# A routed FFN behind cross-attention: its second bias added on TensorE, its weight subtraction in four pieces, and ScalarE's order exchanged

## The chip, the cores and the metric

The kernel runs on one core of a Trainium2 chip, in one launch. The metric is the device time in microseconds of a whole execution; the median of three runs counts.

## What is computed

Two blocks in a row, on x of 2 x 1024 tokens with 256 features, all in float32:

```python
x = x + xattn(layernorm(x), ctx, mask, Wq, Wkv, Wproj, bproj)   # 16 heads, 154 keys, softmax with one added zero logit
x = x + ffn(layernorm(x), router_w, w1, b1, w2, b2)

def ffn(x, ...):                                   # N = 2048 tokens, E = 8 experts, D = 256, F = 1024
    logits = x_flat @ router_w.T
    chosen_e, chosen_p = argmax(softmax(logits)), max(softmax(logits))
    pos = (place of the token in its expert's queue); kept = pos < C        # C = 384
    buf[chosen_e, pos] = x_flat * kept
    h = gelu(einsum('ecd,edf->ecf', buf, w1) + b1, approximate=False)
    eo = einsum('ecf,efd->ecd', h, w2) + b2
    y = eo[chosen_e, pos] * (chosen_p * kept)
```

b2 has the shape (8, 256). The change touches how it is added, how w2 is made ready, and some orders.

## The kernel before, in words

Matmuls need more precision than one pass of the reduced format (fp32r) gives, so each operand is split: hi is a ScalarE copy into the format, lo is the difference x - hi. A product is then three matmuls: hi x hi, hi x lo, lo x hi.

**Attention** works on four chunks of 512 tokens. Its order is written out by hand: `schedule()` places every step (scores, values, scan, divide, fold, route and so on) into numbered slots, 21 per chunk, by the tables SCANS_AT, VALUES_AT, DIVIDE_AT and their like. All engines walk through the same list, each doing its own part. SyncE (SP) issues the loads and stores in an order of its own: `store_rows(c)` writes the finished rows of a chunk (to a scratch `rows` and to the output), `maxima(c)` copies nmT, the negated maxima, into the q tiles. The attention's own tiles are in a scope that is closed before the expert stage opens its tiles in the same memory.

**Routing** finds which rows belong to which of 8 experts x 3 tiles of 128 places. Each expert has one to three tiles with tokens in them. `tiles_code` holds their number, and TensorE branches on it: a hidden phase is 384 wide (CAP) with three tiles, otherwise 256 wide, and a result of a tile that holds nothing is skipped.

**An expert** e goes over the engines like this, with every weight tile double buffered (slot s = e % 2):
- GpSimd (`gather`) fetches its three row tiles xg by indirect DMA, two experts ahead; (`low2`) makes w2_lo of expert e + 1 by one subtraction of 2048 elements a partition (L705) once ScalarE has made w2_hi; and stores the three result tiles by indirect DMA (L725).
- VectorE (`normalise`, L1556) makes gn of expert e + 1 from xg. In `lows` it makes h_lo (L1589) for each of the 8 chunks of 128 hidden features, and after every second chunk a quarter of w1_lo of expert e + 1 (`low1`, L1510). For each of three tiles it then adds b2 to the PSUM result (L1577, into the tile y1), multiplies by the gate and adds the residual (L1581, xg <- y1, xg). After tile 0 comes `turned`, gT_lo of expert e + 1 (L1563).
- TensorE does `hidden` for 8 chunks (L1016, 6 matmuls each) into 4 PSUM banks, `result` for tile 0 (L1028, 24 matmuls), `turn` (the transposes of gn for expert e + 1, L1006), and `result` for tiles 1 and 2.
- ScalarE (`gelus`) runs two gelus per chunk: into h32 (L1230), of which there are two tiles, and into h_hi (L1231). Then come `turned` (gT_hi, L1204), w2_hi of expert e + 1 (`high2`, L1237) and w1_hi of expert e + 2 (`high1`, L1234).

So a gelu into h32 waits for the h_lo two chunks back, and TensorE, four PSUM banks ahead, waits for the gelus. b2 is loaded once, broadcast over 128 partitions (1 MB, L562), after the first expert's rows have landed; VectorE waits for it ahead of expert 0. SyncE issues the loads of w1 and w2 of expert 2 and on behind it.

Of the kernel before, what the change touches and what calls it, by code (L numbers as in the profile page):

```python
# [14 lines left out]
P = 128  # L15
# [26 lines left out]
SCANS_AT = ([0, 0, 0, 1, 1, 2, 3, 4, 4, 5, 6, 8, 8, 9, 11, 13, 14, 14, 15, 15],  # L42
            [0, 0, 2, 2, 4, 4, 5, 5, 6, 7, 8, 8, 9, 10, 12, 13, 14, 14, 16, 17],
            [0, 1, 2, 3, 4, 4, 5, 6, 6, 7, 7, 8, 9, 10, 12, 13, 14, 15, 16, 17])
VALUES_AT = ([4, 8, 10, 14, 18, 20],
            [7, 7, 10, 14, 20, 20],
            [5, 8, 10, 14, 19, 20],
            [7, 9, 9, 16, 19, 20])
DIVIDE_AT = ([10, 14, 14],
            [11, 13, 14],  # L50
            [11, 14, 14],
            [11, 13, 13])
LAST_DIVIDE_AT = ([20, 21, 22],
            [21, 21, 22],
            [20, 20, 21])
# [12 lines left out]
PLACE_AT = (64, 68, 80)  # L68
SLOT_AT = (71, 73, 84)
# [157 lines left out]
def build(nc, x, ctx, mask, wq, wkv, wproj, bproj, router, w1, b1, w2, b2, out):  # L227
# [26 lines left out]
    FAR = float(2 * NTOK)  # L254

# [13 lines left out]
    with ExitStack() as stack:  # L269
# [24 lines left out]
        more = sb("more", [1, 1], I32)  # L294
        w1_sb = [sb("w1_sb0", [P, KC, F])]
# [19 lines left out]
        b1_sb = sa("b1_sb", [E * FC, P])  # L315
        headsel = sa("headsel", [P, HH])
# [54 lines left out]

        spare = negm[:, :, :].rearrange("p t m -> p (t m)")
# [17 lines left out]
        b2_sb = sb("b2_sb", [P, E, D])  # L390
# [6 lines left out]
        y1 = sb("y1", [P, JT, D])  # L397
# [29 lines left out]
        h_full, h_made, y_read, y_made = sem("h_full"), sem("h_made"), sem("y_read"), sem("y_made")  # L427
# [32 lines left out]
        def _(sp):  # L460
# [71 lines left out]
            load_x(3)  # L532
            for stage, c in STAGES:
# [37 lines left out]
        def _(pool):  # L571
# [3 lines left out]
            def make_consts():  # L575
# [15 lines left out]
                steps.up(p.tensor_copy(identb[:, :], ident[:, :]))  # L591
                steps.settle()
# [19 lines left out]
            def make_late_consts():  # L612
# [12 lines left out]
                steps.up(p.memset(xr[:, :, D + 2:ROW], 0.0))  # L625
                steps.settle()
# [91 lines left out]
            for e in range(E):  # L718
# [4 lines left out]
                for j in range(JT):  # L723
                    pool.wait_ge(y_made, JT * (e + 1) + j + 1)
# [7 lines left out]
        def _(pe):  # L732
# [900 lines left out]
```

## Time and profile before

| | us |
|---|---|
| median of 3 runs | 362.68 |
| lowest and highest | 359.42, 365.46 |
| the profiled execution's own time | 363.72 |
| its span, first to last instruction | 361.9 |
| mean granted TensorE clock | 0.919 of full |

The page gives TensorE 299.8 us of busy time (83% of the span), VectorE 265.5 (73%), ScalarE 173.3 (48%) and GpSimd 141.3 (39%). These are means over stages with different limits: up to 41 us loads and the first projections, 41 to 202 attention, 202 to 218 routing and the first gathers, then the experts. Busy times of consecutive matmuls overlap, so durations of a stretch are read from starts.

### The profile page before, as it was taken

To read this page: it belongs to the slowest core of one execution; us is meant where nothing else is said; L and a number is where in the kernel's file an instruction comes from. 1 tells how busy PE (TensorE), PEld (TensorE's weight loads), DVE (VectorE), ACT (ScalarE), POOL (GpSimd) and SP (SyncE) were. 2 spreads that over 40 slices of the span, in tenths; PEclk is the share of its full clock that TensorE was granted. 3 is DMA by queue.
4 is the path that set the end of the run, shared out by engine and by line. 5 is a ranking of instruction groups with operands and counts; after the bars stand their busy time and mean duration, and the time that the engine had idled before them with its cause. 6 is when DMAs were issued, how large, how long until landed. Compare 5 with 4: busy or idle time off the path is not lost.

```text
span 361.9 us, 5476 instructions
## 1 busy us (share of the span) xinstructions
PE 299.8 (83%) x1805; PEld 213.3 (59%) x1819; DVE 265.5 (73%) x621; ACT 173.3 (48%) x307; POOL 141.3 (39%) x152
## 2 busy tenths in 40 slices
PE   3898799899999899969977217969899989999760
PEld 2445344446455455535535217959799979999760
DVE  6879677759973886667686635795969796979960
ACT  5363244434354424524561222855575857676540
POOL 7899006000410010000103084084848684846443
PEclk9999999999999999989997555987989989999895
DMA  8828694024713560030045339645353645521000
GB/s 222 250 59 232 183 239 162 1 57 122 184 27 119 166 127 1 14 109 2 0 146 204 119 68 310 204 142 176 115 169 116 220 145 161 165 44 37 4 16 11
DMA packets 33076, 43.84 MB, mean 121 GB/s; under 512 B 6267, under 2 KB 24183, under 8 KB 32913
## 3 DMA queue, kind: packets, MB, share of 16 engines
q1 hardware_dynamic: 30737, 38.26, 35.6%
q0 software_dynamic: 2304, 5.14, 5.3%
q8 instruction: 19, 0.31, 0.4%
q14 instruction: 16, 0.13, 0.1%
HBM read 32.24 MB, written 12.22 MB: 123 GB/s over the span
## 4 chain that ended last, share of the span: by engine, by line
PE 58%; DVE 14%; issue 13%; DMA 6%; ACT 4%; SPq 3%; POOL 1%; DVEq 0%; POOLq 0%; ACTq 0%
PE bank L1028 12%; PE bank L1016 9%; PE bank L879 4%; PE bank L858 4%; PE bank L882 4%; PE bank L907 4%; PE bank L855 4%; PE bank L818 3%; PE bank L819 3%; DMA qs<-q_dram 2%; PE bank L897 2%; PE bank L862 2%; PE bank L763 2%; DVE y L1577 2%; DVE ot L1354 2%
## 5 line engine op out<-in xcount | busy, mean ns | idle before, releaser
L1130 ACT ACTIVATE pt<-bank 128x512 f32<-128x512 f32 x80 | 46.9, 597 | 67.1 <-PE bank L858 55.8
L1333 DVE TENSOR_REDUCE mx<-bank 128x4 f32<-128x512 f32 x64 | 41.7, 681 | 11.0 <-PE bank L819 10.4
L1230 ACT ACTIVATE h<-bank,b1T 128x256 f32<-128x256 f32 (+1 forms) x64 | 33.6, 525 | 33.5 <-DVE h_lo L1589 19.3
L705 POOL TENSOR_TENSOR w_lo<-w_sb,w_hi 128x2048 fp32r<-128x2048 f32 x7 | 32.2, 4607 | 41.0 <-ACT w_hi L1237 41.0
L670 POOL TENSOR_SCALAR var<-xr 128x1 f32<-128x1 f32 (+1 forms) x7 | 1.8, 260 | 118.1 <-DVE xr L1377 118.1
L1016 PE MATMUL bank<-gT_hi,w_hi 128*128 128x256 f32 (+1 forms) x128 | 32.7, 341 | 13.7 <-ACT h_hi L1231 10.4
L1028 PE MATMUL bank<-w_hi,h_hi 128*128 128x256 f32 x136 | 40.0, 294 | 0.1
L858 PE MATMUL bank<-qs,ks_main 128*128 128x512 f32 x64 | 37.3, 594 | 2.4 <-DMA qs<-q_dram 1.9
L1028 PE MATMUL bank<-w_lo,h_hi 128*128 128x256 f32 x136 | 39.0, 287 | 0.0
L1028 PE MATMUL bank<-w_hi,h_lo 128*128 128x256 f32 x136 | 38.9, 286 | 0.0
L1581 DVE SCALAR_TENSOR_TENSOR xg<-y,xg 128x256 f32<-128x256 f32 x24 | 37.8, 1574 | 0.8
L712 POOL DMA_INDIRECT xg<-rows,tok_load x24 | 31.3, 1303 | 16.5 <-DVE tok_load L1493 9.5
L1589 DVE TENSOR_TENSOR h_lo<-h,h_hi 128x256 fp32r<-128x256 f32 (+1 forms) x64 | 29.5, 471 | 8.6 <-ACT h_hi L1231 7.8
L819 PE MATMUL bank<-kd_hi,q_hi 128*128 128x512 f32 x64 | 35.0, 583 | 0.0
L1231 ACT ACTIVATE h_hi<-bank,b1T 128x256 fp32r<-128x256 f32 (+1 forms) x64 | 33.7, 526 | 0.0
L1016 PEld LDWEIGHTS bank<-gT_hi,w_hi 128*128 128x128 f32 x128 | 23.6, 215 | 16.0 <-ACT h_hi L1231 12.0
L1016 PE MATMUL bank<-gT_lo,w_hi 128*128 128x256 f32 (+1 forms) x128 | 31.6, 332 | 0.0
L1016 PE MATMUL bank<-gT_hi,w_lo 128*128 128x256 f32 (+1 forms) x128 | 31.5, 331 | 0.0
L725 POOL DMA_INDIRECT out_dram<-xg,tok_store x24 | 27.1, 1127 | 10.5 <-DVE xg L1581 6.7
L855 PE MATMUL bank<-maskT,identb 128*128 128x512 bf16 x66 | 25.7, 389 | 3.1 <-issue 3.1
L1028 PEld LDWEIGHTS bank<-w_hi,h_hi 128*128 128x128 f32 x136 | 26.5, 195 | 0.9 <-DVE h_lo L1589 0.7
L818 PE MATMUL bank<-negm,identb 128*128 128x512 bf16 x64 | 24.9, 389 | 2.3 <-DVE mx L1333 1.6
(171 smaller groups left out, 662.5 us busy)
## 6 DMA issues: line engine op xcount, KB each, us to landing
w_sb<-in_L_ffn_w_dram SPq DMA_DIRECT2D x16, 1024.0 KB, 5.8
qs<-q_dram SPq DMA_DIRECT2D x12, 512.0 KB, 7.0
rows<-xr SPq DMA_DIRECT2D x4, 520.0 KB, 3.0
xr<-in_x_dram SPq DMA_DIRECT2D x4, 512.0 KB, 5.5
q_dram<-q_hi SPq DMA_DIRECT2D x4, 512.0 KB, 2.9
q_dram<-q_lo SPq DMA_DIRECT2D x4, 512.0 KB, 3.6
out_dram<-xr SPq DMA_DIRECT2D x4, 512.0 KB, 4.2
b_sb<-in_L_ffn_b_dram SPq DMA_DIRECT2D x1, 1024.0 KB, 7.2
```

The costliest lines, as they stand in the source:

```text
L705: p.tensor_tensor(w2_lo[e % 2][:, :, :], w2_sb[e % 2][:, :, :], w2_hi[e % 2][:, :, :].bitcast(F32), ALU.subtract).then_inc(w2lo_made, 1)
L818: mm(ps[:, :], identb[:, :], m_, start=True, stop=False)
L819: ins = mm(ps[:, :], q_hi[c % 2][:, half, tok_], kd_hi[:, half, 4 * h4:4 * h4 + 4, 0:P], start=False, stop=True)
L855: mm(ps[:, :], identb[:, :], maskT[c % 2][:, 0 if a is not None else 1, :], start=True, stop=False)
L858: ins = mm(ps[:, :], ks_main[b][:, g, a, :], qs[c % 2][:, g, :], start=False, stop=True)
L1016: ins = mm(ps[:, 0:width], w_[s][:, k, chunk], g_[:, s, k, 0:width], start=(n == 0), stop=(n == 3 * KC - 1))
L1028: ins = mm(ps[:, 0:D], h_[:, f, tile_], w_[s][:, f, :], start=(n == 0), stop=(n == 3 * FC - 1))
L1130: a.activation(pt[:, n % UN, :], st_bank[n % 2][:, :], ACT.Exp, scale=SCALE).then_inc(exp_done, 1)
L1230: a.activation(h32[:, f % 2, 0:width], h_bank[f % 4][:, 0:width], ACT.Gelu, bias=b_)
L1231: a.activation(h_hi[:, f, 0:width], h_bank[f % 4][:, 0:width], ACT.Gelu, bias=b_).then_inc(h_made, 1)
L1333: v.tensor_reduce(mx[:, t, 4 * u:4 * u + 4], scan_bank(c, n)[:, :].rearrange("p (h m) -> p h m", h=4), AX_X, ALU.max).then_inc(scan_read, 1)
L1581: v.scalar_tensor_tensor(out=r[:, 0:D], in0=y1[:, j, :], scalar=r[:, D + 2:D + 3], in1=r[:, 0:D], op0=ALU.mult, op1=ALU.add).then_inc(y_ma ...
```

## The change

**b2.** Three small loads put its 8 rows into partitions 0, 32 and 64 on, into an attention tile (`ot`) that isn't in use yet. GpSimd splits them in `make_late_consts` into three bf16 parts whose sum is b2 (`b2_parts`, 72 partitions; the unused ones zero), and makes `b2_row`, which holds a one for expert e in column e in each of the three groups. Every `result` then begins with a bf16 matmul of b2_row's column e, broadcast to 128 columns, with b2_parts. VectorE's b2 addition and the tile y1 are gone, and L1581 reads PSUM. VectorE's first divide waits for the third signal of the constants, since it writes `ot`. The 1 MB load goes, and with it SyncE's waits in front of it.

**w2_lo** is made in four pieces of 512 elements, and result 0 waits for each as it needs it. **h32** has four tiles. **ScalarE** makes w2_hi ahead of gT_hi. **SyncE** copies nmT ahead of the row stores. The tables of slots are shifted by a slot or so in many places. Several counts that were started above zero are now counted from zero, with the same meaning.

```diff
-SCANS_AT = ([0, 0, 0, 1, 1, 2, 3, 4, 4, 5, 6, 8, 8, 9, 11, 13, 14, 14, 15, 15],
+SCANS_AT = ([0, 0, 1, 1, 2, 2, 3, 4, 5, 5, 6, 8, 8, 9, 11, 13, 13, 15, 16, 16],
...
-VALUES_AT = ([4, 8, 10, 14, 18, 20],
+VALUES_AT = ([4, 8, 10, 15, 18, 20],
...
-STATS_AT = (7, 5)
+STATS_AT = (6, 5)
-TURN_AT = (13, 19)
+TURN_AT = (12, 18)
-MASK_AT = (21, 22)
+MASK_AT = (22, 23)
...
+    HB = 4
+    B2R = 2 * RP + E
...
+        b2_left = ot[0:B2R, 0, 0:D]
...
-        h32 = sb("h32", [P, 2, CAP])
+        h32 = sb("h32", [P, HB, CAP])
...
             load_x(3)
+            sp.wait_ge(consts_made, 1)
+            for part_ in range(3):
+                sp.dma_start(ot[RP * part_:RP * part_ + E, 0, 0:D], b2).then_inc(l_b2, 16)
...
                 if stage == "mix":
-                    if c:
-                        store_rows(c - 1)
-                    else:
+                    if c == 0:
                         load_w1(0, 0)
                         load_w2(0, 0)
                     if c < NCH - 1:
                         maxima(c + 1)
+                    if c:
+                        store_rows(c - 1)
...
-            sp.wait_ge(tok_made, 1)
-            sp.wait_ge(l_first[JT - 1], 16)
-            sp.dma_start(b2_sb[:, :, :], b2.rearrange("(a e) d -> a e d", a=1).to_broadcast([P, E, D])).then_inc(l_b2, 16)
             for e in range(2, E):
                 sp.wait_ge(w1lo_made, (e - 1) * 4)
                 load_w1(e, e % 2)
-                sp.wait_ge(w2lo_made, e - 1)
+                sp.wait_ge(w2lo_made, (e - 1) * 4)
                 load_w2(e, e % 2)
...
+                steps.up(p.memset(b2_row[:, :], 0.0))
+                pool.wait_ge(l_b2, 48)
+                steps.up(p.tensor_copy(b2_parts[:, :], b2_left))
+                steps.settle()
+                for part_ in range(3):
+                    rows_ = slice(RP * part_, RP * part_ + E)
+                    steps.up(p.tensor_copy(b2_row[rows_, :], ident[rows_, rows_]))
+                    steps.settle()
+                steps.up(p.tensor_tensor(b2_left, b2_left, b2_parts[:, :], ALU.subtract))
+                steps.settle()
+                steps.up(p.tensor_copy(b2_mid[:, :], b2_left))
+                steps.settle()
+                steps.up(p.tensor_copy(b2_parts[RP:RP + E, :], b2_mid[RP:RP + E, :]))
+                steps.settle()
+                steps.up(p.tensor_tensor(b2_left, b2_left, b2_mid[:, :], ALU.subtract))
+                steps.settle()
+                steps.up(p.tensor_copy(b2_parts[2 * RP:B2R, :], ot[2 * RP:B2R, 0, 0:D]))
...
-                p.tensor_tensor(w2_lo[e % 2][:, :, :], w2_sb[e % 2][:, :, :], w2_hi[e % 2][:, :, :].bitcast(F32),
-                                ALU.subtract).then_inc(w2lo_made, 1)
+                for n in range(4):
+                    fs = slice(n * FC // 4, (n + 1) * FC // 4)
+                    p.tensor_tensor(w2_lo[e % 2][:, fs, :], w2_sb[e % 2][:, fs, :], w2_hi[e % 2][:, fs, :].bitcast(F32),
+                                    ALU.subtract).then_inc(w2lo_made, 1)
...
             def result(e, s, j):
+                mm(ps[:, 0:D], b2_row[:, e:e + 1].to_broadcast([B2R, P]), b2_parts[:, :], start=True, stop=False)
                 for f in range(FC):
                     if j == 0:
-                        pe.wait_ge(hlo_made, e * FC + (f + 3))
+                        pe.wait_ge(hlo_made, e * FC + (f + 1))
+                        pe.wait_ge(w2lo_made, e * 4 + f // 2 + 1)
...
                 with act.Else():
                     gelus(e, CAP - P)
                 if e + 1 < E:
-                    turned(e + 1, 1 - s)
                     act.wait_ge(l_w2[1 - s], 16 * ((e + 1) // 2 + 1))
                     for j in range(JT):
                         if e:
                             act.wait_ge(y_full[j], e)
                     high2(1 - s)
+                    turned(e + 1, 1 - s)
...
-                    act.wait_ge(hlo_made, e * FC + (f + 1))
+                    if e * FC + f >= HB:
+                        act.wait_ge(hlo_made, e * FC + f + 1 - HB)
...
                 if n == 0:
                     if t0 == 0:
                         dve.wait_ge(pv_done, 3 * hf + 3)
+                    if hf == 0:
+                        dve.wait_ge(consts_made, 3)
...
-                    v.tensor_tensor(y1[:, j, :], y_bank[(JT * s + j) % 2][:, 0:D], b2_sb[:, e, :], ALU.add).then_inc(y_read, 1)
-                    v.scalar_tensor_tensor(out=r[:, 0:D], in0=y1[:, j, :], scalar=r[:, D + 2:D + 3], in1=r[:, 0:D],
+                    v.scalar_tensor_tensor(out=r[:, 0:D], in0=y_bank[(JT * e + j) % 2][:, 0:D], scalar=r[:, D + 2:D + 3], in1=r[:, 0:D],
                                            op0=ALU.mult, op1=ALU.add).then_inc(y_made, 1)
...
-            dve.wait_ge(l_b2, 16)
```

## Rows read from the trace of the kernel before

**Rows 1.** Windows of three stretches: busy us by engine, then clock, DMA share, GB/s.

```profile
41.00:202.00 161.00, 148.15 (x828) 78.25 (x842) 116.61 (x330) 67.11 (x124) 18.93 (x31) 0.96 0.35 101
218.00:361.90 143.90, 120.06 (x834) 117.22 (x834) 107.97 (x177) 83.76 (x155) 81.66 (x49) 0.89 0.40 127
340.00:346.00 6.00, 5.28 (x32) 5.07 (x30) 5.33 (x3) 2.30 (x6) 5.54 (x3) 0.72 0.01 3
```

**Rows 2.** Chain of waits, end of expert 3: start, us, what.

```profile
287.92 0.43 DVE y L1577
288.42 4.03 issue
...
296.02 3.91 PE bank L1016 x12
```

**Rows 3.** Timelines of GpSimd and VectorE, the same place: start, us.

```profile
287.62 4.62 POOL L705 TENSOR_TENSOR w_lo<-w_sb,w_hi 128x2048 fp32r<-128x2048 f32 x1 [2.44 <-ACT w_hi L1237]
...
288.38 4.14 DVE L1581 SCALAR_TENSOR_TENSOR xg<-y,xg 128x256 f32<-128x256 f32 x1
...
292.89 0.49 DVE L1581 SCALAR_TENSOR_TENSOR xg<-y,xg 128x256 f32<-128x256 f32 x1
```

**Rows 4.** Chain of waits: TensorE in experts 0 and 5, end of 7.

```profile
232.12 2.86 PE bank L1028 x24
...
309.14 8.45 PE bank L1016 x48
317.59 2.85 PE bank L1028 x24
320.44 0.66 PE bank L1006 x6
...
351.03 0.43 DVE y L1577
```

**Rows 5.** Timeline of TensorE, hidden phases of experts 6 and 7.

```profile
326.63 0.40 PE L1016 MATMUL bank<-gT_hi,w_hi 128*128 128x256 f32 x2
326.87 0.39 PE L1016 MATMUL bank<-gT_lo,w_hi 128*128 128x256 f32 x2
...
339.24 0.50 PE L1016 MATMUL bank<-gT_hi,w_hi 128*128 128x256 f32 x2 [1.99 <-DVE y L1577]
```

**Rows 6.** Groups by form, 215 to 362 us: count, busy us, mean ns, idle before.

```profile
L1028 PE MATMUL bank<-w_hi,h_hi 128*128 128x256 f32 x136 | 40.0, 294 | 0.1
...
L1230 ACT ACTIVATE h<-bank,b1T 128x384 f32<-128x384 f32 x24 | 14.2, 592 | 11.2 <-DVE h_lo L1589 8.4 <-PE bank L1016 2.7
```

**Rows 7.** Timeline of TensorE in expert 0.

```profile
226.60 0.50 PE L1016 MATMUL bank<-gT_hi,w_hi 128*128 128x256 f32 x2 [0.91 <-ACT h_hi L1231]
```

**Rows 8.** Timelines of SyncE and TensorE at the last chunk boundary.

```profile
154.02 1.88 SPq L505 DMA_DIRECT2D qs<-nmT  x2
...
158.31 0.38 PE L855 MATMUL bank<-maskT,identb 128*128 128x512 bf16 x1 [3.08 <-issue]
```

**Rows 9.** Chain, third gather; tile xg, landing from 212 and from 216 to 222.

```profile
212.31 3.65 DMA xg<-rows,tok_load
...
DMA to landing us min/median/max: 2.8/6.2/8.2
...
DMA to landing us min/median/max: 6.6/7.8/8.2
```

**Rows 10.** Chain of waits in the first stage.

```profile
12.64 4.72 DMA k_dram<-k_lo
```

**Rows 11.** Timeline of GpSimd: first store of expert 0, last gather for expert 3.

```profile
239.46 1.04 POOL L725 DMA_INDIRECT out_dram<-xg,tok_store  x1
...
247.15 1.35 POOL L712 DMA_INDIRECT xg<-rows,tok_load  x1 [0.30 <-issue]
```

**Rows 12.** Timelines of GpSimd and VectorE in the first stage.

```profile
10.32 1.62 POOL L634 TENSOR_SCALAR negm<-mask_sb 128x512 bf16<-128x512 uint8 x1 [0.87 <-DMA mask_sb<-in_mask_BxSxS_bk_dram]
10.84 1.54 DVE L1311 TENSOR_TENSOR kd_hi<-k_hi,headsel 128x1280 fp32r<-128x1280 f32 x1
```

More of the change, by code:

```diff
@@ L294, in build @@
         more = sb("more", [1, 1], I32)
+        b2_parts = sb("b2_parts", [2 * RP + E, D], BF16)
+        b2_row = sb("b2_row", [2 * RP + E, E], BF16)
         w1_sb = [sb("w1_sb0", [P, KC, F])]
@@ L1020, in result, with hidden_all @@
             def result(e, s, j):
-                ps = y_bank[(JT * s + j) % 2]
+                ps = y_bank[(JT * e + j) % 2]
                 tile_ = slice(j * P, (j + 1) * P)
-                n = 0
+                mm(ps[:, 0:D], b2_row[:, e:e + 1].to_broadcast([B2R, P]), b2_parts[:, :], start=True, stop=False)
                 for f in range(FC):
                     if j == 0:
-                        pe.wait_ge(hlo_made, e * FC + (f + 3))
-                    for h_, w_ in ((h_hi, w2_hi), (h_hi, w2_lo), (h_lo, w2_hi)):
-                        ins = mm(ps[:, 0:D], h_[:, f, tile_], w_[s][:, f, :], start=(n == 0), stop=(n == 3 * FC - 1))
-                        n += 1
+                        pe.wait_ge(hlo_made, e * FC + (f + 1))
+                        pe.wait_ge(w2lo_made, e * 4 + f // 2 + 1)
+                    for n, (h_, w_) in enumerate(((h_hi, w2_hi), (h_hi, w2_lo), (h_lo, w2_hi))):
+                        ins = mm(ps[:, 0:D], h_[:, f, tile_], w_[s][:, f, :], start=False, stop=(f == FC - 1 and n == 2))
                 ins.then_inc(y_full[j], 1)
+            def hidden_all(e, s, width):
+                for f in range(FC):
+                    if e * FC + f >= 4:
+                        pe.wait_ge(h_made, e * FC + f - 3)
+                    hidden(s, f, width)
             def expert(e):
@@ L1035, in expert @@
                 tiles = (tiles_code >> (e * 2)) & 3
-                pe.wait_ge(gTlo_made, (e + 2) * len(TURNS))
+                pe.wait_ge(gTlo_made, (e + 1) * len(TURNS))
                 pe.wait_ge(w1lo_made, (e + 1) * 4)
                 with pe.If(tiles > JT - 2):
-                    for f in range(FC):
-                        pe.wait_ge(h_made, e * FC + (f + 1))
-                        hidden(s, f, CAP)
+                    hidden_all(e, s, CAP)
                 with pe.Else():
-                    for f in range(FC):
-                        pe.wait_ge(h_made, e * FC + (f + 1))
-                        hidden(s, f, CAP - P)
-                pe.wait_ge(w2lo_made, e + 1)
-                pe.wait_ge(y_read, e * JT + 1)
+                    hidden_all(e, s, CAP - P)
+                if e:
+                    pe.wait_ge(y_made, JT * e - 1)
                 result(e, s, 0)
@@ L1056, in expert @@
                         pe.sem_inc(y_full[j], 1)
+            pe.wait_ge(consts_made, 3)
             pe.wait_ge(tok_made, 1)
@@ L1513, in low2 @@
                 dve.wait_ge(w2hi_made, n)
-                v.tensor_tensor(w2_lo[s][:, :, :], w2_sb[s][:, :, :], w2_hi[s][:, :, :].bitcast(F32), ALU.subtract).then_inc(w2lo_made, 1)
+                for q in range(4):
+                    fs = slice(q * FC // 4, (q + 1) * FC // 4)
+                    v.tensor_tensor(w2_lo[s][:, fs, :], w2_sb[s][:, fs, :], w2_hi[s][:, fs, :].bitcast(F32), ALU.subtract).then_inc(w2lo_made, 1)
             for b in range(B):
@@ L1587, in lows @@
                 for f in range(FC):
-                    dve.wait_ge(h_made, e * FC + (f + 5))
-                    v.tensor_tensor(h_lo[:, f, 0:width], h32[:, f % 2, 0:width], h_hi[:, f, 0:width].bitcast(F32),
+                    dve.wait_ge(h_made, e * FC + f + 1)
+                    v.tensor_tensor(h_lo[:, f, 0:width], h32[:, f % HB, 0:width], h_hi[:, f, 0:width].bitcast(F32),
                                     ALU.subtract).then_inc(hlo_made, 1)
```

54 lines of the change are left out of this document (25 added, 29 removed).

## The prediction

> **What bounds the kernel now.** I read the windows by stage first. From 41 to 202 us TensorE is busy 148.15 of 161 us: attention is bound by TensorE, and an edit elsewhere can win there at most the 12.9 us that TensorE stands idle. From 218 us, in the eight experts, TensorE is busy 120.06 of 143.9 us at a granted clock of 0.89, with VectorE at 107.97, ScalarE at 83.76 and GpSimd at 81.66 us [rows 1]. So no other engine is full there, yet TensorE has gaps and is slowed besides. The chain of waits says where the gaps come from: after the y of tile 1 at 287.92 stand 4.03 us of "issue", then gn, and only at 296.02 does TensorE's hidden phase resume, at half speed (12 matmuls take 3.91 us) [rows 2]. The timeline turns the "issue" into a culprit: the fused multiply-add at L1581, which takes 0.49 us at 292.89, takes 4.14 us at 288.38, and it ends just after GpSimd's w2 subtraction (287.62, 4.62 us) does. The b2 addition at 287.92, which reads PSUM and one SBUF tile, takes 0.43 us under the same subtraction [rows 2, 3]. That pair is the evidence of the case: VectorE's instruction with two SBUF inputs waits for GpSimd's, and the one with PSUM as an input does not. While VectorE waits, h_lo isn't made, ScalarE has only two h32 tiles, and TensorE runs out of PSUM banks.
>
> **The experts' sizes.** 24 of the gelus are 384 wide, so three experts have the wide form, which goes with three result tiles; 136 matmuls of each of three kinds are 17 results of 8 [rows 6]. That leaves 8 results for five narrow experts: experts 0, 1 and 3 have two, and 6 and 7 one; 2, 4 and 5 are the wide ones. Expert 5 shows what one costs when nothing is late: 8.45 us hidden, 2.85 per result, 0.66 for the turn, and the next expert's hidden phase starts at 326.63, 17.5 us after 309.14 [rows 4, 5]. Narrow matmuls come in pairs 0.24 us apart, so 48 take 5.7 us [rows 5].
>
> **Term 1, the stall of experts 1 to 5.** L1577 goes, and L1581 reads PSUM. Its nearest row is L1577 itself under the subtraction, 0.43 us, and I take that [rows 2]; the bound on the bad side is the 4.14 us of today [rows 3]. ScalarE now makes w2_hi before it waits for the turned tiles, about when TensorE is in result 0, so the subtraction starts some 2 us earlier, comes in four pieces of about 1.2 us (4.62 over 4, plus a fixed part), and is mostly over when gn, which reads SBUF, follows the last y. The four h32 tiles let ScalarE run three chunks ahead of VectorE, about 2 us, which covers what is left. Then TensorE sets the pace: two narrow experts at 5.7 + 2 x 2.85 + 0.66 = 12.05, three wide ones at 17.65, 77.0 us. Added are 13 bias matmuls of 256 columns, at the 0.12 us that one result matmul takes (2.85 / 24) [rows 4]: 1.6 us; if their weights, one column spread over 128, don't load behind the matmul before, up to the 0.294 us of one L1028 matmul's busy time, 3.8 us [rows 6]. Sum 78.6. Before, it is 91.65 us from the end of result 1 of expert 0 (232.12 + 2.86) to 326.63 [rows 4, 5]. Gain 13.0.
>
> **Term 2, experts 6 and 7 and the end.** Expert 6: 5.7 + 2.85 + 0.12 + 0.66 = 9.3, then the 1.99 us that TensorE waits for the turned tiles stay, since nothing covers them in a one-tile expert [rows 5]. That is 11.3 against 12.6 (326.63 to 339.24). Expert 7: the clock of 0.72 between 340 and 346 [rows 1], where TensorE had just been idle, means about 3.4 us at the lower level, 1.7 us lost; I leave it in, as that gap stays. So 5.7 + 2.85 + 0.12 + 1.7 = 10.4 against 11.8 (339.24 to 351.03) [rows 4, 5]. The b2 addition at the end, 0.43, goes [rows 4]. Gain 1.3 + 1.4 + 0.4 = 3.1.
>
> **Term 3, expert 0.** Its VectorE waits for the broadcast b2 load; TensorE has 0.91 us of idle from it [rows 7]. Gain 0.9, bounds 0 and 0.9.
>
> **Term 4, the maxima's store.** At the last chunk boundary SyncE issues rows and output stores of 1 MB just ahead of the two small copies of nmT at 154.02, and TensorE stands until 158.31 [rows 8]. The change puts the copies first. A quick transfer here lands in 2.8 us [rows 9]; so 4.3 could fall by 0 to 1.5. I take 1.0. The stores then go out later, and nobody waits for them until the gathers, 50 us on.
>
> **Term 5, the first gathers.** This one costs. SyncE used to wait for the slots and for the first gathered rows before it issued b2 and the next weights. Those waits are gone, so the 1 MB load of w1 for expert 2 leaves as soon as w1_lo of expert 0 is made, and runs beside expert 0's three gathers, on which TensorE waits. The last landed after 3.65 us; the gathers issued beside such loads took 6.6 to 8.2, median 7.8 [rows 9]. Those had up to three loads beside them, this one has one: I take half the difference, 2.0, bounds 0 and 4.5.
>
> **Term 6, the start.** SyncE issues three more small loads of b2 ahead of the key copies, and GpSimd clears one more tile before its first signal. The chain runs through k_dram at 12.64, and SyncE is on it [rows 10]. I take 0.4 lost, between 0 and 1.3. Splitting b2 into three parts is eleven small GpSimd instructions, in a stretch where GpSimd has nothing due; VectorE's first divide now waits for them, and 7 us of work (L705 of [rows 3] scaled down to 256 elements and 72 partitions, a fixed part each; an estimate) is done before it. If it weren't, each us late would be a us lost there.
>
> **The shifted slots** (scans, values, divides, folds) reorder work on a TensorE that is nearly full. Value 0, bounds 3 either way, which is a quarter of the 12.9 us idle.
>
> **Sum.** 13.0 + 3.1 + 0.9 + 1.0 - 2.0 - 0.4 = 15.6 us; 361.9 - 15.6 = 346.3 us of span. The profiled execution took 363.72, 1.8 more than its span, so 348.1; it stands 1.0 above the median of the three runs, 362.68. That gives 347.
>
> **Rivals.** *GpSimd gets behind (353 to 356).* Three stores and three gathers take it from 239.46 to 248.50, 9.0 us [rows 11]; with the subtraction, 5.0 in pieces, that is 14.0 per expert, more than the 12.05 of TensorE in a narrow one. So the subtraction behind expert 0 and expert 3 slides about 2 us late, into the start of the next hidden phase, where h_lo and w1_lo have two SBUF inputs. If each piece blocks one of them, VectorE loses up to 3 us more than the four h32 tiles cover, in two or three experts: 6 to 9 us. Against it: a two-input multiply of kd_hi, started at 10.84 within a GpSimd instruction of 10.32 to 11.94, took 1.54 us for 1280 elements, no longer than its elements need [rows 12]; and wide experts give GpSimd 5 us back. The Trainium skill (SBUF — State Buffer, "SBUF: two separate sides") has it that a VectorE instruction with two SBUF inputs and a GpSimd one that reads SBUF exclude each other for the whole instruction. The 4.14 us row agrees, the 1.54 us row does not; by the rule the sum would be this rival's, by the second row the forecast's.
>
> *Load beside the first gathers at its full price, or TensorE at half clock for longer (350 to 352).* 4.5 in place of 2.0, and another 1 to 2 us for a clock that falls in gaps I don't foresee.
>
> *The slots help (341 to 344).* Three us from the order in attention, and the gathers untouched.
>
> *The new L1581 waits all the same (358).* Then it meets the earlier subtraction at y of tile 0, and with it the turned tiles: about 2.5 us late in three narrow two-tile experts, 3.5 in expert 6. That is 11 us of the gain lost. The change would not do what it says. Row 287.92 speaks against it [rows 2].
>
> *Slower (371).* w2_hi now stands in front of the turned tiles in ScalarE's queue, with its wait for the w2 load. If the load lands late, the turned tiles and with them the next hidden phase wait. It decides once the load lands over 2 us after the last gelu; at 3.5 us late in all seven experts, 24 us are lost against the forecast. A load takes a few us and is issued behind the subtraction two experts back, over ten us earlier, which is why I give it little.
>
> **How the numbers follow.** Forecast 0.56, GpSimd behind 0.17, gathers or clock 0.08, slots help 0.10, new L1581 waits 0.06, slower 0.03. Two per cent, 7.3 us, is about what a measurement of this kernel can tell from no change; that line lies at 355.4. Faster is the forecast, the gathers, the slots and most of the first rival, 0.88; within 2% the rest of it and the waiting L1581, 0.09; slower 0.03. The range goes from 339 (slots help, cheap gathers, a clock that stays up in expert 7) to 356 (GpSimd behind, bias matmuls at their upper price).
>
> **What would show it.** Every L1581 near 0.5 us, none over 1.3. The subtraction in 28 pieces, starting before y of tile 0. Two-tile narrow experts of 12 to 12.5 us, wide ones of 18. No TensorE wait on h_hi over 1 us. The clock at 1.0 from 228 us to expert 7. The third gather landing later than 3.65 us. I am wrong if gn, h_lo or w1_lo take over 1 us in several experts, if the experts keep their lengths though L1581 is short, or if attention ends more than 3 us off 202.

## The result, and the profile after

| | before | after |
|---|---|---|
| median of the runs, us | 361.19 (4 runs, 359.42 to 365.46) | 343.28 (4 runs, 341.62 to 344.05) |
| profiled execution, us (span) | 363.72 (361.9) | 341.62 (339.9) |
| TensorE's mean granted clock | 0.919 | 0.945 |

The ratio after to before is 0.951, interval 0.944 to 0.959: 17.9 us less by the medians, where 15.6 were forecast (347 us, range 339 to 356). All ratios here leave disturbed runs out; medians are of all runs. The two profiled executions differ by 22.0 us, more than the medians do; where the other 4 come from is one of the questions below.

The windows of after answer to [rows 1] (busy us by engine, TensorE, its weight loads, VectorE, ScalarE, GpSimd; then clock, DMA share, GB/s); the last one is the wait ahead of expert 7.

```profile
41.00:202.00 161.00, 146.85 (x851) 77.25 (x850) 119.42 (x348) 68.30 (x125) 19.35 (x31) 0.96 0.37 105
218.00:339.90 121.90, 109.24 (x842) 107.88 (x840) 69.94 (x150) 84.17 (x154) 80.85 (x68) 0.96 0.42 130
318.00:324.00 6.00, 3.81 (x32) 3.57 (x31) 2.99 (x8) 3.36 (x9) 5.54 (x5) 1.00 0.02 4
```

In the expert stage VectorE fell from 107.97 to 69.94 us busy. TensorE fell from 120.06 to 109.24 without having less to do: busy time times clock is 106.9 and 104.9, so about 9 of the 10.8 us were work that a lower clock had stretched (0.89, now 0.96). The chain at the end of expert 3 answers to [rows 2]:

```profile
266.29 0.13 PE bank L1049
266.41 2.85 PE bank L1055 x24
269.27 0.66 PE bank L1032 x6
269.92 0.11 PE bank L1049
270.03 2.88 PE bank L1055 x24
272.91 3.16 PE bank L1042 x18
```

There is nothing but TensorE in it: bias matmul, result, turn, bias matmul, result, and the next hidden phase without a gap, 18 matmuls in 3.16 us where [rows 2] had 12 in 3.91. GpSimd and VectorE at the same place, as in [rows 3]:

```profile
269.44 5.06 POOL L730 TENSOR_TENSOR w_lo<-w_sb,w_hi 128x512 fp32r<-128x512 f32 x4
...
269.31 0.48 DVE L1612 SCALAR_TENSOR_TENSOR xg<-bank,xg 128x256 f32<-128x256 f32 x1 [0.95 <-PE bank L1055]
270.37 1.02 DVE L1597 TENSOR_TENSOR gT_lo<-bank,gT_hi 128x512 fp32r<-128x512 f32 x2 [0.58 <-ACT gT_hi L1234]
272.95 0.88 DVE L1612 SCALAR_TENSOR_TENSOR xg<-bank,xg 128x256 f32<-128x256 f32 x2 [1.56 <-PE bank L1055]
275.89 0.43 DVE L1590 TENSOR_SCALAR gn<-xg 128x256 f32<-128x256 f32 x1 [2.06 <-DMA xg<-rows,tok_load]
```

This is the reading to take home. The subtraction is as long as before (5.06 us in four pieces), and all that VectorE does from 269.44 to 274.50 has PSUM as an input: y, the turned tiles, y again. The first instruction with SBUF inputs alone, gn, comes at 275.89. The change didn't make the conflict smaller, it took everything that can conflict out of that stretch. The place is not as clean everywhere. The last y here ends at 273.83, before the subtraction does (274.50); it is its own late rows that keep gn away until 275.89. In expert 0 gn starts while the last piece still runs (to 231.54), and its three take 1.24 us where 1.06 is usual:

```profile
226.50 5.04 POOL L730 TENSOR_TENSOR w_lo<-w_sb,w_hi 128x512 fp32r<-128x512 f32 x4 [8.17 <-ACT w_hi L1268]
...
231.11 1.24 DVE L1590 TENSOR_SCALAR gn<-xg 128x256 f32<-128x256 f32 x3
```

TensorE through the experts, as in [rows 4]:

```profile
223.78 2.85 PE bank L1055 x24
...
230.28 5.69 PE bank L1042 x48
...
308.98 5.69 PE bank L1042 x48
...
320.50 5.96 PE bank L1042 x48
...
326.59 2.86 PE bank L1055 x24
...
329.47 0.50 DVE xg L1612
```

Experts 1 to 5 take 308.98 - 230.28 = 78.7 us (91.65 before). The wait ahead of expert 7 and the groups of matmuls, gelus and y answer to [rows 5, 6]:

```profile
320.50 0.51 PE L1042 MATMUL bank<-gT_hi,w_hi 128*128 128x256 f32 x2 [2.19 <-DVE xg L1612]
```

```profile
L1055 PE MATMUL bank<-w_hi,h_hi 128*128 128x256 f32 x136 | 39.8, 293 | 0.0
...
L1261 ACT ACTIVATE h<-bank,b1T 128x384 f32<-128x384 f32 x24 | 14.0, 583 | 7.7 <-PE bank L1042 7.7
...
L1612 DVE SCALAR_TENSOR_TENSOR xg<-bank,xg 128x256 f32<-128x256 f32 x24 | 11.1, 482 | 24.4 <-PE bank L1055 24.3
...
L1049 PE MATMUL bank<-b_parts,b_row 72*128 72x256 bf16 x17 | 4.8, 281 | 0.0
```

The gelus waited for h_lo before; now they wait for TensorE's banks alone. The 24 multiply-adds fell from 37.8 us (1574 ns each) to 11.1. The last chunk boundary, SyncE's issues and then TensorE, as in [rows 8]:

```profile
151.65 1.34 SPq L509 DMA_DIRECT2D qs<-nmT  x2
153.03 0.44 SPq L514 DMA_DIRECT2D rows<-xr  x1
```

```profile
154.66 0.38 PE L880 MATMUL bank<-maskT,identb 128*128 128x512 bf16 x1 [1.81 <-issue]
```

The stall is 1.81 us where it was 3.08. And the first gather, GpSimd and then VectorE, beside [rows 9]:

```profile
203.86 3.47 POOL L737 DMA_INDIRECT xg<-rows,tok_load  x1 [9.48 <-DVE tok_load L1525]
207.63 1.00 POOL L737 DMA_INDIRECT xg<-rows,tok_load  x1 [0.30 <-issue]
```

```profile
203.66 2.47 DVE L1542 TENSOR_TENSOR w_lo<-w_sb,w_hi 128x512 fp32r<-128x512 f32 x4
```

The first gather takes 3.47 us on GpSimd and the next six 1.00 each; VectorE's w1_lo subtractions run beside the first. That is not the whole condition: VectorE's four subtractions for w2_lo of expert 0, as long (2.49 us from 214.97), run beside the eighth and the ninth gather, which take 1.06 (215.46) and 1.50 us (216.82). From tok_load (202.76) to the first hidden phase (215.50) it is 12.74 us; before, 12.32.

**Where the 22.0 us of the two profiles are.** Attention up to tok_load 3.4 (206.15, now 202.76); first gathers -0.4; expert 0 1.7 (16.5, now 14.8); experts 1 to 5 12.95; experts 6, 7 and the stores 4.35 (35.3, now 30.9).

### The profile page after: what moved, and what is told of

It reads as the page before. It is cut to its first block, busy times and chain, and to the rows that moved or that the text cites. A ratio compares the mean times of both kernels' runs of the same rounds, so it can differ in the third digit from the quotient of the medians.

```text
span 339.9 us, 5559 instructions
## 1 busy us (share of the span) xinstructions
PE 289.9 (85%) x1836; PEld 205.1 (60%) x1836; DVE 231.3 (68%) x600; ACT 174.6 (51%) x307; POOL 148.2 (44%) x184
## 4 chain that ended last, share of the span: by engine, by line
PE 77%; DVE 12%; DMA 3%; issue 3%; ACT 2%; POOL 1%; SPq 0%; DVEq 0%; POOLq 0%; ACTq 0%
PE bank L1042 17%; PE bank L1055 14%; PE bank L880 5%; PE bank L904 5%; PE bank L907 4%; PE bank L932 4%; PE bank L843 4%; PE bank L844 4%; PE bank L883 4%; PE bank L788 3%; PE bank L922 2%; DMA xg<-rows,tok_load 2%; PE bank L887 2%; DVE ot L1386 2%; PE bank L1032 2%
## 5 line engine op out<-in xcount | busy, mean ns | idle before, releaser
L1261 ACT ACTIVATE h<-bank,b1T 128x256 f32<-128x256 f32 (+1 forms) x64 | 34.5, 539 | 23.7 <-PE bank L1042 23.6
L730 POOL TENSOR_TENSOR w_lo<-w_sb,w_hi 128x512 fp32r<-128x512 f32 x28 | 35.2, 1291 | 20.5 <-ACT w_hi L1268 20.4
L1620 DVE TENSOR_TENSOR h_lo<-h,h_hi 128x256 fp32r<-128x256 f32 (+1 forms) x64 | 29.7, 472 | 10.8 <-ACT h_hi L1262 9.6
L737 POOL DMA_INDIRECT xg<-rows,tok_load x24 | 29.3, 1222 | 16.5 <-DVE tok_load L1525 9.5
L880 PE MATMUL bank<-maskT,identb 128*128 128x512 bf16 x80 | 30.7, 384 | 3.6 <-issue 2.1
L750 POOL DMA_INDIRECT out_dram<-xg,tok_store x24 | 28.0, 1167 | 10.4 <-issue 6.2
L1042 PE MATMUL bank<-gT_hi,w_hi 128*128 128x256 f32 (+1 forms) x128 | 29.5, 313 | 3.5 <-DVE xg L1612 2.2
L1042 PE MATMUL bank<-gT_lo,w_hi 128*128 128x256 f32 (+1 forms) x128 | 29.2, 311 | 0.0
L1042 PE MATMUL bank<-gT_hi,w_lo 128*128 128x256 f32 (+1 forms) x128 | 29.1, 309 | 0.0
L1612 DVE SCALAR_TENSOR_TENSOR xg<-bank,xg 128x256 f32<-128x256 f32 x24 | 11.1, 482 | 24.4 <-PE bank L1055 24.3
L1055 PEld LDWEIGHTS bank<-w_hi,h_lo 128*128 128x128 f32 x136 | 25.7, 189 | 0.0
L1055 PEld LDWEIGHTS bank<-w_lo,h_hi 128*128 128x128 f32 x136 | 25.7, 189 | 0.0
```

Source lines behind the costliest of these rows:

```text
L730: p.tensor_tensor(w2_lo[e % 2][:, fs, :], w2_sb[e % 2][:, fs, :], w2_hi[e % 2][:, fs, :].bitcast(F32), ALU.subtract).then_inc(w2lo_made, 1)
L737: p.indirect_dma_start(xg[:, j, :], None, rows, bass.IndirectOffsetOnAxis(ap=tok_load[:, j:j + 1], axis=0), bounds_check=NTOK - 1, oob_is_ ...
L880: mm(ps[:, :], identb[:, :], maskT[c % 2][:, 0 if a is not None else 1, :], start=True, stop=False)
L1042: ins = mm(ps[:, 0:width], w_[s][:, k, chunk], g_[:, s, k, 0:width], start=(n == 0), stop=(n == 3 * KC - 1))
L1261: a.activation(h32[:, f % HB, 0:width], h_bank[f % 4][:, 0:width], ACT.Gelu, bias=b_)
L1620: v.tensor_tensor(h_lo[:, f, 0:width], h32[:, f % HB, 0:width], h_hi[:, f, 0:width].bitcast(F32), ALU.subtract).then_inc(hlo_made, 1)
```

## The experiments

Each kernel is the kernel after with the named edits undone or added. The first four shared a chip and its runs of before (median 361.58), the next four another (363.57), the last four a third (361.55).

**1. y through SBUF again, all else new** (sbuf_new).

```diff
...
+ v.tensor_copy(y1[:, j, :], y_bank[(JT * e + j) % 2][:, 0:D]).then_inc(y_read, 1)
+ dve.wait_ge(y_read, JT * e + j + 1)
- v.scalar_tensor_tensor(out=r[:, 0:D], in0=y_bank[(JT * e + j) % 2][:, 0:D], ...
+ v.scalar_tensor_tensor(out=r[:, 0:D], in0=y1[:, j, :], ...
```

> The changed kernel, but VectorE first copies y from PSUM into y1 and the multiply-add then reads y1 and xg, both in SBUF; the bias matmul, the four pieces, the new ScalarE order and four h32 tiles stay. Theory A, the PSUM input is what frees the multiply-add: it meets the pieces of w2_lo at tile 0 and tile 1 in the narrow experts, single ones take 1.2 to 5 us, and the kernel is 5 to 11 us slower than the changed one (348 to 354). Theory B, the earlier and finer subtraction alone does it: multiply-adds stay under 1.3 us and the kernel is within 2 us of the changed one.

Measured: 355.06 us, ratio 0.979 (0.967 to 0.992); experts 1 to 5 88.25 us (231.24 to 319.49). GpSimd and VectorE at the y of tile 1 of expert 1:

```profile
244.76 5.04 POOL L731 TENSOR_TENSOR w_lo<-w_sb,w_hi 128x512 fp32r<-128x512 f32 x4
```

```profile
243.69 0.43 DVE L1615 COPY y<-bank 128x256 f32<-128x256 f32 x1 [1.56 <-PE bank L1056]
244.15 5.94 DVE L1617 SCALAR_TENSOR_TENSOR xg<-y,xg 128x256 f32<-128x256 f32 x1
250.02 0.42 DVE L1615 COPY y<-bank 128x256 f32<-128x256 f32 x1
```

The copy takes 0.43 us, the same sum with y in SBUF 5.94, and it ends when all four pieces have. Two more took 5.00 and 5.71 us (experts 2 and 4). But the other nine multiply-adds that met the pieces, in experts 0, 3, 5 and 6, took 0.94 to 1.36 us: there VectorE came in behind one piece. GpSimd and VectorE in expert 0:

```profile
227.50 5.22 POOL L731 TENSOR_TENSOR w_lo<-w_sb,w_hi 128x512 fp32r<-128x512 f32 x4 [8.14 <-ACT w_hi L1269]
```

```profile
228.12 0.94 DVE L1617 SCALAR_TENSOR_TENSOR xg<-y,xg 128x256 f32<-128x256 f32 x1
```

In those four experts GpSimd had stood waiting for w2_hi ahead of its first piece, in the other three it had not. Whether that decides, no run shows.

**2. y from PSUM, the old arrangement around it** (psum_old): one subtraction, the turned tiles ahead of w2_hi on ScalarE, two h32 tiles.

```diff
+ turned(e + 1, 1 - s)
  act.wait_ge(l_w2[1 - s], 16 * ((e + 1) // 2 + 1))
  ...
  high2(1 - s)
- turned(e + 1, 1 - s)
...
- for n in range(4):            # four tensor_tensor of FC // 4
+ p.tensor_tensor(w2_lo[e % 2][:, :, :], w2_sb[e % 2][:, :, :], ...
...
- HB = 4
+ HB = 2
```

> The changed kernel with the PSUM input and the bias matmul kept, but the subtraction in one piece, gT_hi ahead of w2_hi in ScalarE's order, and two h32 tiles, as before. Theory A alone (the input decides, the rest is trimming): multiply-adds of 0.5 us and at most 3 us slower than the changed kernel. Theory C (the wait only moves to the next instruction that reads SBUF): the multiply-adds take 0.5 us, but the first gn behind them takes 3 to 4 us, and the kernel is 9 to 12 us slower than the changed one (352 to 355).

Measured: 351.22 us, ratio 0.969 (0.961 to 0.977). Experts 1 to 5 take 85.0 us (231.61 to 316.61). The multiply-add is down to 0.48 us, but the wait is still there, one instruction further on (GpSimd, VectorE):

```profile
231.36 4.61 POOL L728 TENSOR_TENSOR w_lo<-w_sb,w_hi 128x2048 fp32r<-128x2048 f32 x1 [10.07 <-ACT w_hi L1266]
...
328.68 4.58 POOL L728 TENSOR_TENSOR w_lo<-w_sb,w_hi 128x2048 fp32r<-128x2048 f32 x1 [5.95 <-ACT w_hi L1266]
```

```profile
231.81 0.88 DVE L1608 SCALAR_TENSOR_TENSOR xg<-bank,xg 128x256 f32<-128x256 f32 x2 [1.56 <-PE bank L1053]
232.60 4.18 DVE L1586 TENSOR_SCALAR gn<-xg 128x256 f32<-128x256 f32 x3
...
330.09 3.78 DVE L1616 TENSOR_TENSOR h_lo<-h,h_hi 128x256 fp32r<-128x256 f32 x2 [1.73 <-ACT h_hi L1260]
```

Three gn take 4.18 us (1.2 at 0.41 each), two h_lo 3.78 (0.75 elsewhere). gn has one SBUF tile as input, h_lo two; both waited for the end of the subtraction.

**3. Both undone, the bias matmul kept** (sbuf_old: the edits of 1 and 2).

> Both undone: y1 in SBUF, and the subtraction in one piece, the old ScalarE order and two h32 tiles; the bias matmul stays, in place of the addition a copy. All theories: the expert stage is that of the kernel before, the multiply-adds at tile 1 take 4.1 us, and the time is 12 to 15 us above the changed kernel's (355 to 358). Beside the run with the PSUM input and the rest old it tells what the input alone is worth: A says 9 us or more, C says under 2.

Measured: 358.74 us, ratio 0.988 (0.978 to 0.999); six multiply-adds of 4.0 us and one of 4.74 are back. With 1 and 2 this makes the square, in us of the medians:

| | old arrangement | new arrangement |
|---|---|---|
| y through SBUF | 358.7 | 355.1 |
| y from PSUM | 351.2 | 343.3 |

PSUM alone is worth 7.5, the arrangement alone 3.7, both 15.4: 4.2 us belong to neither by itself. (343.3 was measured on another chip than the other three; experiment 4, on theirs, gives the same 343.3.) The runs of sbuf_new lie between 352.3 and 362.2 us, so its corner and the 4.2 are good to a few us only. The traces are firmer. From the first hidden matmul of expert 1 to that of expert 6, sbuf_old takes 89.65 us, sbuf_new 88.25, psum_old 85.01 and the kernel after 78.69: 4.6 for PSUM alone, 1.4 for the arrangement alone, 11.0 for both, so 4.9 belong to neither by itself.

**4. One subtraction in place of four** (one_piece).

> The changed kernel with the subtraction in one piece again, nothing else. If the pieces matter because VectorE gets the port between them: gn takes up to 2 us more where it meets the subtraction (experts 0 and 3), result 0 of the next expert waits for the whole w2_lo only if GpSimd is late, and the time is 0 to 3 us above the changed kernel's. If what counts is only that it starts earlier: no difference.

Measured: 343.31 us, ratio 0.947 (0.938 to 0.957); experts 1 to 5 78.69 us. In this kernel, where next to nothing of VectorE's meets the subtraction, the pieces do nothing.

**5. The old order on ScalarE alone** (order_back): `turned(e + 1, 1 - s)` ahead of the waits and of `high2`, as in 2.

> The changed kernel with gT_hi ahead of w2_hi in ScalarE's order again. The subtraction then starts about 2.5 us later, at the y of tile 1, and its pieces meet gn and the first h_lo of the next expert. If the start of the subtraction is what counts: gn or h_lo of 1 us and more in narrow experts and 2 to 5 us in all. If four pieces and four h32 tiles cover it: within 1 us.

Measured: 346.37 us, ratio 0.955 (0.946 to 0.965), 2.5 us above experiment 6 on the same chip. The intervals of the two ratios overlap; the traces tell them apart, with 80.1 us for experts 1 to 5 here and 79.0 there. GpSimd and VectorE at the end of expert 0:

```profile
231.90 5.13 POOL L730 TENSOR_TENSOR w_lo<-w_sb,w_hi 128x512 fp32r<-128x512 f32 x4 [11.62 <-ACT w_hi L1268]
```

```profile
233.14 4.04 DVE L1590 TENSOR_SCALAR gn<-xg 128x256 f32<-128x256 f32 x3
```

The subtraction starts 0.45 us ahead of the last y of expert 0 (232.35), and gn meets it; in the kernel after it starts at 226.50, 3.8 us ahead of the end of expert 0's last result (230.28). So it is the early start, from the order on ScalarE, that clears the way. One by one, the three gn take 1.45, 1.38 and 1.37 us, and each ends just behind a piece (the last three end at 234.44, 235.74 and 237.03): VectorE comes in between pieces, and its next instruction waits for the next piece.

Beside experiment 2 this run says more. The two differ only in the pieces and in the number of h32 tiles, and experts 1 to 5 take 85.0 us there and 80.1 here. So with the old order on ScalarE, the pieces and the four tiles together cover 4.9 of the 6.3 us that the old arrangement costs. In expert 1 one sees what the tiles do: ScalarE waits for h_lo 2.68 us there (at 237.21) and 1.08 here (at 237.61), and TensorE waits 2.07 us for h_hi there (238.10) and doesn't here. How the 4.9 split between pieces and tiles, no run shows.

**6. Two h32 tiles** (hb2: `HB = 2`).

> The changed kernel with two h32 tiles again. In the changed kernel gn waits for late gathers in experts 1 and 4 (1.7 and 2.1 us of VectorE's idle time) and TensorE doesn't feel it. If the four tiles are the cover: ScalarE waits for h_lo in those experts, TensorE for 1 to 2 us in each, and the time is 1 to 4 us higher. If there is slack anyway: within 1 us.

Measured: 343.91 us, ratio 0.952 (0.943 to 0.961); experts 1 to 5 78.95 us against 78.70. With the new order the third and fourth tile cover at most 0.3 us.

**7. The old slots of attention** (slots_back: the tables from SCANS_AT to SLOT_AT as before).

> The changed kernel with the slot tables of before. In the profiles, tok_load is made 3.4 us earlier in the changed kernel (202.76 against 206.15), of which the shifted slots or the order of the nmT copies must be the cause. If the slots: tok_load 2 to 3.5 us later, the time 2 to 3.5 us higher. If the nmT order: no difference.

Measured: 343.98 us, ratio 0.951 (0.944 to 0.959), tok_load at 205.42.

**8. The old order of SyncE at the chunk boundaries** (sp_back).

```diff
- if c == 0:
-     load_w1(0, 0)
-     load_w2(0, 0)
- if c < NCH - 1:
-     maxima(c + 1)
  if c:
      store_rows(c - 1)
+ else:
+     load_w1(0, 0)
+     load_w2(0, 0)
+ if c < NCH - 1:
+     maxima(c + 1)
```

> The changed kernel with the row stores ahead of the copies of nmT in SyncE's order again. The forecast put 1.0 us on it (0 to 1.5). If it is the stores in front of the copies that held TensorE for 3.08 us at the last chunk boundary: that wait is back, and tok_load 1 to 3 us later. If not: no wait there and the time the same.

Measured: 342.94 us, ratio 0.946 (0.939 to 0.953), tok_load at 206.37. Neither 7 nor 8 can be told from the kernel after by its time, and tok_load spreads by itself: in eight profiles whose code is the same up to there it lies between 202.36 and 206.44. The traces say why. Two windows behind the last chunk boundary, of hb2 and then of guard (experiment 10), whose code is that of the kernel after up to this point:

```profile
156.00:160.00 4.00, 3.37 (x15) 2.07 (x13) 3.52 (x19) 1.84 (x4) 0.00 (x0) 1.00 0.45 152
160.00:164.00 4.00, 3.49 (x23) 1.74 (x23) 3.54 (x20) 1.45 (x3) 0.00 (x0) 1.00 0.00 0
```

```profile
156.00:160.00 4.00, 3.55 (x10) 2.46 (x9) 3.58 (x19) 1.37 (x3) 0.00 (x0) 0.61 0.40 135
160.00:164.00 4.00, 3.31 (x23) 1.70 (x23) 2.41 (x10) 0.98 (x3) 0.00 (x0) 0.96 0.00 0
```

TensorE, which stood 1.81 us at the boundary, goes on at full clock in the one execution and for over 3 us at 1.2 GHz in the other. Another such spell comes or doesn't between 42 and 46 us (0.65 in early_guard, 1.00 in guard). By their order in time, that one is called the first below and the one behind the boundary the second. The moment at which ScalarE makes w1_hi of expert 0, some 20 us ahead of tok_load, sorts by them:

| spells | all new (after, experiments 1 to 6, 9 to 11) | slots old | SyncE old | both old |
|---|---|---|---|---|
| none | 182.01, 182.65 | | | |
| the second | 184.03, 184.14 | | | 185.53 (before) |
| the first | 183.72, 184.33, 184.99 | 184.68 | | |
| both | 185.22, 185.71, 186.46 | | 187.06 | 186.79 (minimal) |

One spell costs about 2 us, two about 3.5. Along a row, the slots alone show nothing, SyncE's order 0.6 to 1.8 us, both together 0.3 to 1.6. With rows that scatter by over a us themselves, these are bounds and not sizes.

**9. w1_lo of expert 0 made earlier** (early_low1), to find what stretches the first gather.

```diff
  if step == "fold":
+     if c == NCH - 1 and i == TT - 1:
+         low1(0, 1, 0)
+         low1(0, 1, 1)
      fold(c, i)
  ...
      logits(c, i)
+     if c == NCH - 1 and i in (1, 2):
+         low1(0, 1, i + 1)
  ...
      fill()
-     for quarter in range(4):
-         low1(0, 1, quarter)
```

> Changed against the kernel after: the four w1_lo subtractions of expert 0 no longer stand behind the slot tables on VectorE (2.47 us from 203.66, with w1_hi ready since 183.9); two go ahead of the last fold of attention's tail, two behind the logits of tiles 1 and 2, where VectorE is idle 1.24, 1.18 and 0.69 us. Theory (the first gather takes 3.47 us at GpSimd instead of 1.0 because VectorE's two-SBUF-input subtractions run beside it, and TensorE's start of expert 0 hangs on the gathers): the first gather takes 1.0 to 1.3 us, the first hidden phase starts about 10.3 us after tok_load instead of 12.7; time about 341. Rival 1 (the third gather's landing sets the start, and it lands as late as before because transfers run one after the other): the first gather is short, but the hidden phase still starts 12.3 to 12.7 us after tok_load; time 343. Rival 2 (the pieces delay the end of the tail by standing in VectorE's queue): tok_load later than the 202.4 to 206.4 seen so far, nothing gained.

**10. SyncE's old waits ahead of the loads for expert 2** (guard).

```diff
+ sp.wait_ge(tok_made, 1)
+ sp.wait_ge(l_first[JT - 1], 16)
  for e in range(2, E):
```

> Changed against the kernel after: SyncE again waits for the slot tables and for the third first gather before it issues the w1 and w2 loads for expert 2. It is the test of term 5, which put 2.0 us on the load beside the first gathers. Theory now (that term was mis-sized, the load costs the gathers 0 to 0.4 us): the first hidden phase starts 12.3 us after tok_load instead of 12.7, the load leaves about 5 us later and is still early enough for w1_hi of expert 2; time 343, the same within a us. Rival (the forecast's size was right and something else had hidden it): the hidden phase starts 10.5 to 10.9 us after tok_load, time 341.

**11. Both** (early_guard).

> Both edits together: w1_lo of expert 0 made in the tail of attention, and SyncE's wait for the first gathers before the loads for expert 2. In early_low1 the load of w1 for expert 2 would leave at about 199.5, right behind the store of the last rows, and so run beside that store and the first gathers; here it can't. If the gathers are what counts: first gather 1.0 us, the first hidden phase 10.0 us after tok_load, time 340.5, at most 0.5 us under early_low1. If the third landing sets the start whatever the issue (rival 1 of early_low1): 12.3, time 343.

Measured: early_low1 342.14 us, ratio 0.946 (0.941 to 0.951); guard 344.48, 0.953 (0.949 to 0.958); early_guard 342.38, 0.940 (0.934 to 0.946). The first gathers of early_low1:

```profile
206.17 1.31 POOL L737 DMA_INDIRECT xg<-rows,tok_load  x1 [9.48 <-DVE tok_load L1530]
207.78 1.00 POOL L737 DMA_INDIRECT xg<-rows,tok_load  x1 [0.30 <-issue]
```

The first takes 1.31 us instead of 3.47. From tok_load to the first hidden phase:

| | us | to the end of expert 0 |
|---|---|---|
| after | 12.74 | 27.5 |
| guard | 12.33 | 27.4 |
| early_low1 | 10.43 | 24.5 |
| early_guard | 10.56 | 24.4 |

So the load beside the gathers costs 0.4 us and no more, and VectorE's subtractions cost 1.8 (early_guard against guard) to 2.3 (early_low1 against after). On one chip, early_low1 and early_guard are 2.3 and 2.1 us faster than guard by the medians, as the theory had it. The two have the lowest medians here, with 342.94 for sp_back (on another chip) close behind. One profile by itself would have hidden it, 340.7 us of span against the 339.9 of after: early_low1 had the first spell in attention and another in expert 7 (its hidden phase took 7.48 us, after's 5.96).

**12. Only the matmul, PSUM and ScalarE's order** (minimal: the edits of 4, 6, 7 and 8 together).

> Changed against the kernel after: one subtraction in place of four pieces, two h32 tiles in place of four, the old slots of attention, the old order of SyncE at the chunk boundaries. What stays of the change is b2 in the matmul with y from PSUM, and the new order of ScalarE. Theory (these two carry the whole gain; undone one by one, each of the other four edits moved the time by less than a us): 343 to 345, experts 1 to 5 in 78.7 to 79.5 us. Rival (the pieces and the four h32 tiles each cover for the other, so that one alone undone shows nothing and both undone do): h_lo or gn waits over 1 us behind the subtraction in several experts, experts 1 to 5 in 82 us or more, time 347 to 350.

Measured: 346.50 us, ratio 0.958 (0.954 to 0.963), 2.0 above guard on the same chip. Experts 1 to 5 take 78.69 us, so with the new order on ScalarE the rival (pieces and tiles covering for each other) is out. The time lies ahead of tok_load (207.30, guard 203.85). Of these 3.5 us about 1.5 are a spell, since minimal's profile has both and guard's the second alone. SyncE and TensorE at the last boundary, and TensorE of sp_back there:

```profile
155.31 1.89 SPq L509 DMA_DIRECT2D qs<-nmT  x2
```

```profile
159.57 0.38 PE L878 MATMUL bank<-maskT,identb 128*128 128x512 bf16 x1 [3.06 <-issue]
```

```profile
158.82 0.38 PE L880 MATMUL bank<-maskT,identb 128*128 128x512 bf16 x1 [2.22 <-issue]
```

The stall is 3.06 us with slots and SyncE's order both old (3.08 in [rows 8]), 2.22 with SyncE's order old alone, 1.82 with the slots old alone, 1.81 with both new. The expectation, 343 to 345, was 1.5 us too low: I had added up two effects that each vanished in the spread.

## Why the prediction was right, step by step

The sign, the place and the size were right; the sum was 2.3 us short of the medians' 17.9.

**What bounds the kernel.** Right: VectorE's instruction with SBUF inputs behind GpSimd's subtraction. The square shows it with all else held (5.94 us with y in SBUF, 0.48 with y in PSUM).

**Term 1, the stall of experts 1 to 5.** Forecast 78.6 us, measured 78.7; gain 12.95 for 13.0. The bias matmul adds 0.12 us as forecast (0.11 and 0.13 in the chain), though each is 281 ns busy. But of the reasons that I gave, two carry nothing as long as the third holds: the pieces (experiment 4) and the four h32 tiles (6). It is the earlier start, from the order on ScalarE (5), and 12 says that nothing else is needed in this stretch. The pieces and the tiles are a second cover for the same wait: with the old order they are worth 4.9 us (2 against 5). "Mostly over when gn follows" was right for experts 0 and 1, where the last piece still runs for 0.43 and 0.19 us (gn at 231.11 and 245.13). In experts 1 and 3 late rows helped, without which gn would have come over a us earlier.

**Term 2, experts 6 and 7 and the end.** Forecast 3.1, measured 4.35. Expert 6 took 11.5 us for 11.3, its wait for the turned tiles 2.19 for 1.99. Expert 7 took 8.95 for 10.4: I had left the half-clock spell in, and in this execution there was none (1.00 in the window from 318). early_low1 and early_guard, the same code from there on, have it (hidden phase 7.48 in place of 5.96), so the term was right for some executions.

**Term 3, expert 0.** Forecast 0.9, measured 1.7. The 0.91 us of idle is gone; the other 0.8 goes with a clock that rose sooner (0.70 over the 8.15 us of its hidden phase, before 0.60 over the first 7.5), which no run isolates.

**Term 4, the maxima's store.** Forecast 1.0 out of 0 to 1.5; the stall fell by 1.27. Undone alone, SyncE's order brings back 0.4 of it and the slots nothing; it takes both to bring back the whole, so either edit would have done most of it.

**Term 5, the first gathers.** This was the mis-sized one: -2.0 forecast, -0.4 measured (12.74 us against 12.33 in experiment 10). I had taken half the difference to gathers that had stores and further gathers beside them [rows 9]. What really stretches that step was in the profile of before and I didn't look: its first gather takes 3.44 us on GpSimd (207.26) beside VectorE's w1_lo, and experiment 9 shows that w1_lo at this place is the cause (how it acts on the gather stays open). The change doesn't touch it.

**Term 6, the start, and the slots.** The first scores come at 40.53 us, before 41.07: nothing lost where 0.4 was forecast. The slots, forecast 0 with 3 either way, show nothing by themselves; with SyncE's order they take 1.25 us off the boundary's stall (experiment 12).

**The sum against the profiles.** Of the 22.0 us, 2 are the spell behind the boundary, which the profiled execution of before had and that of after hadn't, and 1.5 the one in expert 7. Without them 18.5 are left, close to the medians' 17.9.

**The rivals.** *GpSimd gets behind* is out by its price, not by its mechanism: GpSimd does run late (gn waits 1.65 and 2.06 us for gathers in experts 2 and 4), but its subtraction then meets almost nothing of VectorE's that reads SBUF alone, in those two experts because gn is late itself, and TensorE doesn't wait. Where such a meeting is forced, up to the whole subtraction is paid (4.18 us in 2, 4.04 in 5, 5.00 to 5.94 for three multiply-adds of 1 and 0.94 to 1.36 for nine). The rule of the Trainium skill (SBUF — State Buffer, "SBUF: two separate sides") held for the multiply-add and for h_lo, though in three places of experiment 1 the wait lasted for four instructions and not for one. It doesn't cover gn as I had stated it: gn reads one SBUF tile, and for such an instruction that section of the Trainium skill has the wait only in a mode that uses both ports. Whether gn ran in one, no run here shows. The row of kd_hi [rows 12], 1.54 us inside a GpSimd instruction that reads uint8, stays without an explanation. *The new L1581 waits all the same* is out (0.48 us, none over 0.5). *Slower* is out: no w2 load held the turned tiles up.

## What to carry to other kernels

When an instruction waits for another engine's, moving its own operand away only hands the wait to the next one that reads the same memory: put the long instruction where, for its whole length, the other engine has nothing of that kind, and test that placement by itself. Starting the long instruction earlier did that here. And undo edits together as well as one by one: the pieces and the four tiles showed nothing while the new order stood, and 4.9 us without it. Last, before crediting 2 us to an edit, compare the granted clock of both traces window by window: two executions of one program differ by that much.

## What the runs showed that I had not expected

- Four GpSimd instructions issued back to back let VectorE in behind a piece at most meetings (nine multiply-adds of 0.94 to 1.36 us in experiment 1, the three gn of 5). At three they held it off until the last had ended, for 5.00 to 5.94 us, where the single 4.6 us subtraction made it 4.1. The one of 5.94 had started at 244.15, ahead of the first piece (244.76).
- gn, a tensor_scalar with one SBUF tile and per-row scalars, waits for GpSimd too (4.18 us for three). For this form GpSimd need not even read: in the profile of before the first xn takes 1.87 us (0.41 elsewhere) beside a memset, and does so in all fourteen profiles.

```profile
7.65 1.80 POOL L646 MEMSET negm<- 128x2048 bf16 x1
...
7.73 1.87 DVE L1277 TENSOR_SCALAR xn<-xr,mv,rstd 128x256 f32<-128x256 f32 x1 [1.50 <-POOL rstd L644]
```

- An indirect DMA that takes 1.00 us on GpSimd takes 3.47 beside VectorE's 2.47 us of two-input subtractions, and 1.31 without them. It doesn't always: two more beside subtractions of the same size took 1.06 and 1.50. And a store in expert 2 of the kernel after (246.82) took 3.77 us beside h_lo and w1_lo.
- TensorE's clock falls to 1.2 GHz for over 3 us at the same two places of attention in some executions and not in others of the same code, at 2 us each. At the second it had stood for 1.81 us just before, and ahead of the first it had been busy 3.5 of 6 us (early_low1, from 36 to 42). What decides between the two stays open.
